# Attention's row maxima as pairs of 32-row tiles on TensorE

### What is the reference?

```python
def _mha(x, w_in, b_in, w_out, b_out, num_heads):
    ...
    q = q.reshape(lead + (L, num_heads, dh)) * dh ** (-0.5)
    ...
    scores = jnp.einsum('...qhd,...khd->...hqk', q, k)
    probs = jax.nn.softmax(scores, axis=-1)
    out = jnp.einsum('...hqk,...khd->...qhd', probs, v).reshape(lead + (L, E))
    return out @ w_out.T + b_out
```

### What does the change do?

The maxima of two banks are computed together. For each pair of banks the two heads `j` and `j + 1` take 32 rows each, their matmuls alternate, and each head writes a bank of its own; a g bank now holds one head's two query tiles, an l bank one head's two groups and two query tiles. The reduction writes its maxima to the matching places. The first score matmul of the next chunk now comes ahead of the pair, where it came between the two banks. The scores and outputs keep their matmuls.

```diff
             if c + 1 < chunks[v]:
-                ahead = ahead[:1] + [("st", v, c + 1, 0)] + ahead[1:] + [("st", v, c + 1, 1)]
+                ahead = [("st", v, c + 1, 0)] + ahead + [("st", v, c + 1, 1)]
...
         def max_step(v, n):
             if kind_of(v) == "g":
-                return n // 8, n % 8 // 2, 2 * (n % 2), 2
-            return n // AG, n % AG, 0, 4
+                return n % AJ, slice(n // AJ, n // AJ + 1)
+            return n % AJ, slice(2 * (n // AJ), 2 * (n // AJ) + 2)
...
-                    qt, g, j, heads = max_step(v, n)
-                    nc.vector.tensor_reduce(mx[:, AJ * qt + j:AJ * qt + j + heads, g],
-                                            bank[:, :].rearrange("p (h k) -> p h k", h=heads), AX_X, ALU.max
-                                            ).then_inc(max_done, 1)
+                    j, groups = max_step(v, n)
+                    most = mx[:, :, :].rearrange("p (t j) g -> p j g t", j=AJ)[:, j, groups, :]
+                    if kind_of(v) == "g":
+                        nc.vector.tensor_reduce(most[:, 0, :], bank[:, :].rearrange("p (t k) -> p t k", t=2), AX_X, ALU.max
+                                                ).then_inc(max_done, 1)
+                    else:
+                        nc.vector.tensor_reduce(most, bank[:, :].rearrange("p (g t k) -> p g t k", g=2, t=2), AX_X, ALU.max
+                                                ).then_inc(max_done, 1)
...
+            def maxima_pair(v, n):
+                u, b = unit_of(v), v // 2 % 2
+                out = [fill(("max", v, n + i)) for i in range(2)]
+                if n == 0:
+                    pe.wait_ge(qk_loaded[v % 4], 80 * (v // 4 + 1))
+                q, k = qbd[u % 2], kst[u % 2]
+                j, groups = max_step(v, n)
+                tiles = [(g, HT * b + P * t) for g in range(groups.start, groups.stop) for t in range(2)]
+                width = 512 // len(tiles)
+                for at, (g, first) in enumerate(tiles):
+                    own = slice(HT * b, HT * (b + 1)) if kind_of(u) == "g" else slice(first, first + P)
+                    for i in range(2):
+                        rows = slice(32 * (j + i), 32 * (j + i) + 32)
+                        ins = pe.matmul(out[i][:, width * at:width * (at + 1)], q[rows, g, j + i, first:first + P],
+                                        k[rows, g, own], start=True, stop=True)
+                        if at == len(tiles) - 1:
+                            ins.then_inc(work_mm, 1)
...
-                elif e[0] == "max":
-                    _, v, n = e
-                    u, b = unit_of(v), v // 2 % 2
-                    bank = fill(e)
-                    if n == 0:
-                        pe.wait_ge(qk_loaded[v % 4], 80 * (v // 4 + 1))
-                    q, k = qbd[u % 2], kst[u % 2]
-                    qt, g, j, heads = max_step(v, n)
-                    at = HT * b + P * qt
-                    own = slice(HT * b, HT * (b + 1)) if kind_of(u) == "g" else slice(at, at + P)
-                    width = 512 // heads
-                    for i in range(heads):
-                        ins = pe.matmul(bank[:, width * i:width * (i + 1)], q[:, g, j + i, at:at + P], k[:, g, own],
-                                        start=True, stop=True)
-                    ins.then_inc(work_mm, 1)
+                elif e[0] == "max" and e[2] % 2 == 0:
+                    maxima_pair(e[1], e[2])
```

### What did one profiled run look like?

One profiled execution on the slowest core, in us unless ns is written; L12 is line 12 of the kernel. 1 busy time (PEld: TensorE's weight loads), 2 busy tenths in 40 slices (PEclk: granted clock), 3 DMA queues, 4 the chain that ended last, 5 costly groups with the idle time before them and its releaser, 6 DMA issues. The chain is left out here.

```text
span 524.3 us, 8276 instructions
## 1 busy us (share of the span) xinstructions
PE 420.7 (80%) x3008; PEld 253.6 (48%) x3008; DVE 302.6 (58%) x702; ACT 236.3 (45%) x476; POOL 61.6 (12%) x83
## 2 busy tenths in 40 slices
PE   0748789999999999999964589549999797658991
PEld 0446555657576666676423233335555464442340
DVE  7247455676667676767251455676556636432747
ACT  1210355564666556556670266584333211104654
POOL 9400000500000000000000000003360110100000
PEclk9965599999999999999986699958999968768997
DMA  6379446446875588551121300000000000003002
GB/s 195 105 237 322 129 127 198 124 109 195 198 230 124 149 216 232 143 151 49 44 87 43 82 1 1 1 1 0 1 0 1 1 1 1 1 0 83 0 1 81
DMA packets 37305, 48.00 MB, mean 92 GB/s; under 512 B 5072, under 2 KB 26192, under 8 KB 36688
## 3 DMA queue, kind: packets, MB, share of 16 engines
q1 hardware_dynamic: 37264, 47.47, 32.2%
HBM read 26.75 MB, written 19.14 MB: 88 GB/s over the span
## 5 line engine op out<-in xcount | busy, mean ns | idle before, releaser
L523 DVE TENSOR_REDUCE a_mx<-a_work 128x2 f32<-128x512 f32 (+1 forms) x192 | 124.6, 688 | 55.1 <-PE a_work L717 55.1
L602 ACT ACTIVATE a_probs<-a_st 128x512 f32<-128x512 f32 x192 | 103.5, 599 | 35.5 <-PE a_st L634 23.2
L717 PE MATMUL a_work<-a_kst,a_qbd 128*128 128x256 f32 (+1 forms) x512 | 99.1, 312 | 9.7 <-DMA a_qbd<-scratch_parts 9.7
L717 PEld LDWEIGHTS a_work<-a_kst,a_qbd 128*128 128x128 f32 x512 | 85.0, 211 | 35.0 <-issue 19.3
L634 PE MATMUL a_st<-a_qbd,a_kst 128*128 128x512 f32 x128 | 51.2, 419 | 2.1 <-ACT a_probs L602 2.1
L654 PE MATMUL a_pv<-a_probs,a_vx 128*32 128x256 f32 x512 | 40.9, 391 | 0.4 <-ACT a_probs L602 0.4
L1290 DVE TENSOR_TENSOR r_masked<-r_s,const 128x1024 f32<-128x1024 f32 x16 | 19.4, 1215 | 19.8 <-PE r_s L1422 19.8
L638 PE MATMUL a_st<-a_qbd,a_kst 128*128 128x512 f32 x64 | 29.3, 482 | 1.6 <-ACT a_probs L602 0.9
L484 POOL TENSOR_TENSOR a_o_nrm<-a_o_val,a_o_rec 128x512 f32<-128x512 f32 x8 | 10.2, 1275 | 170.5 <-DMA a_o_rec<-scratch_r 82.1
L634 PEld LDWEIGHTS a_st<-a_qbd,a_kst 128*128 128x128 f32 x128 | 23.0, 188 | 8.4 <-ACT a_probs L602 6.0
L156 PE MATMUL a_work<-const,ln_xn 128*128 128x128 f32 x32 | 7.8, 390 | 23.6 <-DVE ln_xn L142 23.6
(11 more groups left out here) (161 smaller groups left out, 659.7 us busy)
## 6 DMA issues: line engine op xcount, KB each, us to landing
a_kst<-scratch_parts SPq DMA_DIRECT2D x16, 512.0 KB, 4.5
a_qbd<-scratch_parts SPq DMA_DIRECT2D x64, 128.0 KB, 4.8
scratch_parts<-a_khi SPq DMA_DIRECT2D x16, 256.0 KB, 3.1
scratch_parts<-a_qhi SPq DMA_DIRECT2D x16, 256.0 KB, 3.6
scratch_o<-a_o_raw SPq DMA_DIRECT2D x8, 512.0 KB, 2.8
scratch_parts<-a_klo SPq DMA_DIRECT2D x8, 256.0 KB, 3.0
scratch_parts<-a_qlo SPq DMA_DIRECT2D x8, 256.0 KB, 3.8
a_o_rec<-scratch_r SPq DMA_DIRECT2D x8, 256.0 KB, 3.3
```

The costliest lines, as they stand in the source:

```text
L523: nc.vector.tensor_reduce(mx[:, AJ * qt + j:AJ * qt + j + heads, g], bank[:, :].rearrange("p (h k) -> p h k", h=heads), AX_X, ALU.max).the ...
L602: nc.scalar.activation(probs[n % 4][:, 512 * half:512 * (half + 1)], st[m % 3][:, :], ACT.Exp, scale=A_SCALE).then_inc(probs_ready, 1)
L717: ins = pe.matmul(bank[:, width * i:width * (i + 1)], q[:, g, j + i, at:at + P], k[:, g, own], start=True, stop=True)
```

### How fast was the old version?

| | before |
|---|---|
| median of three runs | 529.17 us (528.87 to 529.39) |
| the profiled execution | 526.11 us, its span 524.3 us |
| attention's maxima on TensorE | 512 matmuls, first start 33.5 us, last 250.6 us |
| 182 to 208 us: busy PE / DVE / ACT of 26 us | 25.77 / 17.71 / 15.84, granted clock 1.00 |
| 26 to 52 us: busy PE / DVE / ACT of 26 us | 16.17 / 14.98 / 2.28, granted clock 0.56 |
| one reduction of a 128x512 bank on DVE | 0.69 us, 192 of them |
| one exponential of 128x512 on ACT | 0.60 us, 192 of them |
| g chunk: two bank reductions / two exponentials | 1.38 / 1.20 us |
| l chunk near 120.5 us: start of four 128-key maxima to start of the score matmul behind them | 0.39 us |

### Did it help?

The edit cost 5.4% of the run time.

| | before | after |
|---|---|---|
| median | 529.02 us (527.68 to 529.39) | 557.38 us (555.68 to 559.84) |
| ratio, 95% interval | | 1.0545 [1.0496, 1.0593] |
| profiled execution, its span | 526.11, 524.3 us | 555.68, 553.9 us |
| mean granted clock of that span | 0.886 | 0.832 |

The change made the kernel 5.4% slower.

What follows compares the result with a forecast made beforehand. The prediction took TensorE to bound the attention from about 80 to 250 us; +4.5 us in g chunks and -1 us in l chunks gave 532 us, 0.6% slower, range 521 to 541 us.

Steps and rivals of the forecast that it cites:

- the sum: Attention chunks: 56 g chunks at -0.23 plus about 0.31 give +4.5 us; 28 l chunks at -0.35 plus 0.31, -1 us.
- turns: Around each pair of maxima: a second way in and out of the array's cut per chunk, about 0.2 to 0.35 us.
- the rival case: Way in and out costs only 0.2 us; with the low-clock start the time ends near 522 us; chance of faster 0.35.
- The maxima ahead of the first scores gain nothing: Before the first scores: no gain, since sixteen reductions at 0.69 us already fill 11 us there.
- Two 32-row groups do halve the time of the columns: Maxima of each chunk: two groups run at once, g maxima 0.46 to about 0.23 us, l 0.78 to about 0.43.
- the 0.23 us that was forecast: Maxima of a g chunk: the saving from running two 32-row groups at once, from 0.46 to about 0.23 us.
- The strongest rival: Each pair: 32-row weights load faster, way in and out 0.2 us; g chunks gain 0.03, l 0.15; chance of faster 0.35.

### Why was the prediction wrong?

The prediction said 532 us, 521 to 541; the change took the kernel to 557.4 us, 5.4% slower.

- **The main cause was not in the sum at all.** The sum weighed the time saved by the narrower matmuls against the time of "turns", changes of the array between 128-row and 32-row work, and priced both at full clock; a low clock came up only at the start of the kernel, as a gain in the rival case. But TensorE's granted clock fell to 0.50 (1.2 GHz) from 104.7 to 152.4 us of the attention, where it had held 1.00 before the change. The same work took 56.8 instead of 36.9 us there: 19.9 of the 29.6 us by which the span grew. A second, short fall near 234 us cost about 2 us more. Shown: with two overwritten full matmuls in each wait of TensorE for VectorE's layernorm both falls were gone and the kernel took 532.6 us, ratio 1.011 instead of 1.055.
- **What brought the clock down** in the long fall was two things together: 32-row tiles in the maxima, and a wait for the layernorm of 1.45 us, which the change had made longer (0.93 us before). With waits of 1.46 and 1.48 us but full rows in the same pairs of banks, the clock held (536.1 us). With the wait filled and the tiles kept, it held too; but a filler both ends the idle time and adds full matmuls, and no run tells the two apart. In the kernel before, the fillers gained nothing (528.9 us). This is not yet a rule. In two profiles of the changed kernel three of four such waits were followed by a fall, and the short fall came behind a wait of 0.63 us for a maximum. With the pair of maxima straight behind the outputs the waits were empty but only 1.22 us long, and in the one profile the clock held.
- **What kept it down**: the chunks with 32-row pairs fill TensorE's time, 2.00 of every 2 us from 106 us on, and yet did not raise the clock for 46 us. With the tiles in the l halves alone it was back after 10 us, 4 us into a g half of full matmuls. Four full fillers put into a fall ended it within themselves. In both profiles of the changed kernel the long falls ended behind the second of two projections, and the short one inside eight full 128x128 products. The Trainium skill, "TensorE: Matmul & The Clock Gate", Part 1, says that the clock is throttled by default and that activity releases it. The trace agrees only in part: TensorE was busy in every record of those 46 us and stayed at 0.50.
- **"The maxima ahead of the first scores gain nothing"** was right about the gain and missed a loss: two of three banks are filled at once, so VectorE waits 0.34 us for each pair of g banks. The first two halves had their maxima in place at 58.3 instead of 55.8 us, 2.4 us later; one bank at a time brought them back to 56.0.
- **With the clock held, the total came out near the forecast, in part by luck.** Two 32-row groups do halve the time of the columns: in the last chunk of a g half, where the maxima stand between two groups of outputs, they held the queue 0.66 us before and 0.43 after, the 0.23 us that was forecast. The turns were priced too low: about 0.31 us for one way into the 32-row tiles and out again, while a g chunk grew from 1.71 to 1.87 us in spite of the 0.23 saved, so a way in and out cost 0.39. One turn less in a g chunk made it 1.67 instead of 1.87 us. The Trainium skill, "TensorEngine Tiling (Array Packing)", Key Properties, says that a change of tiling mode drains TensorE. The traces fit that, but show only the time. Against that, less was lost in the last chunks: a g half without projections grew by 0.4 us (14.74 to 15.18), one with them not at all (18.05 to 18.02), and an l half fell by 0.3 or grew by 0.1. So the attention behind the first maxima took 200.4 us with the waits filled, against 198.3 before (199.4 before with the same fillers), where the sum said +3.5. The strongest rival, 0.2 us for a way in and out because 32-row weights would load faster, had half of what it cost; a single 32-row load took as long as a full one in the kernel before (185 against 189 ns).
- **The rest**, 2.1 us up to the fourth shift rows and 2.7 us behind the attention: in the former the clock rose at 73.9 instead of 66.6 us; the latter is code that the diff doesn't touch, and a second profile of the changed kernel took 270.2 us there, as before the change, so it varies between executions.

The order was open to something better: with the pair straight behind the outputs (three turns a chunk), the waits filled and the first maxima by single banks, the kernel took 523.7 us, 0.65% less than before the change (ratio 0.9935, 0.9897 to 0.9973). In a version with four turns and filled waits the clock was lower in four of ten executions; why is open. So is what exactly of a chunk's work counts for the clock: nothing here measured that apart from rows against full array.

### What carries over to other kernels?

Before making TensorE's matmuls smaller, look at the granted clock and at the short waits in that stretch: a kernel that is "busy" with packed tiles can lose the full clock at a wait that it survived with full matmuls, and stay at half for tens of us. Count the turns between array shapes per loop and put work of one shape together; and if two groups run at once, check that the ring of banks still lets the reader work while both are filled.

### What did the runs show of the hardware?

- A PE that is busy in every record can stay at 1.2 GHz: 46 us of 32-row pairs, full scores and outputs did not raise the clock; in another run the clock rose within four full 128x512 products, 1.6 us after the first of them began.
- With 32-row tiles in the chunks around them, three of four waits of 1.43 to 1.45 us were followed by the loss of the full clock; with full rows in the same places, waits of 1.46 and 1.48 us were not. Full rows are no safeguard everywhere: in a run with two overwritten matmuls put ahead of the first maxima, the clock fell at 36.4 us amid full 128x128 products, 2.5 us behind a wait of 1.18 us.
- One turn of the array between matmuls of different shapes costs about 0.2 us in the queue at full clock (1.87 against 1.67 us a chunk), loads of weights included: at a turn the load starts with its matmul (both at 188.52 us), in the kernel before, between matmuls of one shape, 0.11 us ahead of it (163.81 and 163.92 us).
- Two 32-row groups at once, each into a bank of its own: four 256-key matmuls and the turn behind them hold the queue 0.43 us, where four full ones take 0.47.
